# Residual state by fp32 transposes into the last product's accumulators, with new engine orders

## What was changed

In `rows_state` two products with the rounded identity `identr`, of `hTh` and of `hTl`, become one fp32 transpose of `hT` by the fp32 identity `ident`, written by TensorE into the same accumulator. It waits for `hT` in place of `identr`, and `identr` goes away. The queues of all four engines and the order in which the rotating accumulators are used are laid out anew; the operations in them are otherwise the same.

```diff
-            def rows_state(i, p, first):
+            def rows_state(i, p):
 
                 h, at = p // 2, FB[p // 2][p % 2]
-                if first and p == 0:
-                    pe.wait_ge(identr_made, 1)
                 pe.wait_ge(yn_ready[h], nth(i, NBLK * NC, (NBLK - 1) * NC + p % 2))
+                pe.wait_ge(h_ready[h], nth(i, (NBLK - 1) * NC, (NBLK - 1) * NC - 1))
                 for t in range(2):
                     tile = slice((2 * p + t) * P, (2 * p + t + 1) * P)
                     for c in range(NC):
-                        for n, state in enumerate((hTh, hTl)):
-                            pe.matmul(at[:, t * D + c * P:t * D + (c + 1) * P], state[c][:, tile], identr[:],
-                                      start=(t == 0 and c == 0 and n == 0), stop=False, skip_group_check=True)
+                        pe.matmul(at[:, t * D + c * P:t * D + (c + 1) * P], hT[c][:, tile], ident[:],
+                                  start=(t == 0 and c == 0), stop=False, is_transpose=True, skip_group_check=True)
```

TensorE's queue at the start and the end of a batch:

```diff
             def body(i, first, last):
-                project_k(i, 0, first, last)
                 first_high(i, 0, 0, first)
                 first_low(i, 0, 0)
+                project_k(i, 0, first, last)
                 first_high(i, 1, 0, first)
+                variance(i, 0, 0, first, last)
                 first_low(i, 1, 0)
                 project_k(i, 1, first, last)
-                variance(i, 0, 0, first, last)
-                variance(i, 1, 0, first, last)
                 project_k(i, 2, first, last)
                 spread_rstd(i, 0, 0, first, last)
                 project_k(i, 3, first, last)
+                variance(i, 1, 0, first, last)
                 spread_rstd(i, 1, 0, first, last)
...
-                rows_state(i, 1, first)
-                rows_state(i, 0, first)
-                attend(i, 3, first, last)
+                rows_high(i, 1, first)
                 rows_high(i, 0, first)
-                if not last:
-                    xt(i + 1, 0, 1, last)
+                rows_state(i, 2)
+                if not last:
+                    xt(i + 1, 1, 1, last)
+                rows_state(i, 3)
+                rows_low(i, 1)
                 rows_low(i, 0)
-                rows_state(i, 2, first)
-                rows_high(i, 1, first)
-                rows_state(i, 3, first)
+                rows_high(i, 2, first)
```

ScalarE's queue around the first block's gelu (`gelu(i, h, j, m)`: half h, block j, feature half m):

```diff
+                gelu(i, 0, 0, 0)
                 rb_copy(i, 1, 0, last)
-                gelu(i, 0, 0, 0)
                 g_higher(i, 0, 0, 0)
                 k_square(i, 3)
                 gelu(i, 0, 0, 1)
-                g_higher(i, 0, 0, 1)
                 gelu(i, 1, 0, 0)
                 gelu(i, 1, 0, 1)
+                g_higher(i, 0, 0, 1)
                 q_exp(i, 0, 0, last)
                 g_higher(i, 1, 0, 0)
                 g_higher(i, 1, 0, 1)
```

VectorE's queue at the end of a batch, where `finish` adds the FFN's accumulators to the result:

```diff
-                att_y(i, 2, last)
-                if not last:
-                    ln1_normalise(i + 1, 1)
-                if not last:
-                    xt_lower(dve, i + 1, 0, 0)
+                att_y(i, 3, last)
                 finish(i, 0)
-                att_y(i, 3, last)
+                finish(i, 1)
+                att_result(i, 2)
+                att_result(i, 3)
                 if not last:
                     xt_lower(dve, i + 1, 0, 1)
-                att_result(i, 2)
-                finish(i, 1)
-                att_result(i, 3)
+                if not last:
+                    xt_lower(dve, i + 1, 1, 0)
                 finish(i, 2)
                 finish(i, 3)
```

More of the change, by code:

```diff
@@ L32, in bank_uses @@
     uses = [
[2 rows of a table removed]
[2 rows of a table added]
         ("rs", 0, 1), ("var", 1, 1), ("rs", 1, 1), ("q", 1, 1), ("vk",), ("m",),
-        ("out", 0), ("var", 0, 2), ("out", 1), ("rs", 0, 2), ("xt", 0, 0), ("var", 1, 2),
-        ("out", 2), ("rs", 1, 2), ("out", 3), ("xt", 0, 1), ("xt", 1, 0), ("xt", 1, 1)
+        ("xt", 0, 0), ("out", 0), ("var", 0, 2), ("out", 1), ("rs", 0, 2), ("out", 2),
+        ("var", 1, 2), ("xt", 0, 1), ("out", 3), ("rs", 1, 2), ("xt", 1, 1), ("xt", 1, 0)
     ]
@@ L92, in block_kernel @@
         ident = sb("ident", [P, P])
-        identr = sb("identr", [P, P], F32R)
         head_mask = sb("head_mask", [P, P])
@@ L197, in block_kernel @@
         first_sums = sem("first_sums")
-        identr_made = sem("identr_made")
         xT_high, xT_low = sem("xT_high"), sem("xT_low")
@@ L384, in body @@
             def body(i, first, last):
+                add_squares(i, 0, 0)
                 base_x(i, 0, first)
-                add_squares(i, 0, 0)
+                ffn_root(i, 0, 0)
                 add_squares(i, 1, 0)
-                ffn_root(i, 0, 0)
+                base_x(i, 1, first)
                 ffn_root(i, 1, 0)
-                base_x(i, 1, first)
+                base_xn(i, 0, first)
                 g_lower(pool, i, 0, 0, 0)
@@ L393, in body @@
                 g_lower(pool, i, 1, 0, 0)
+                h_lower(pool, i, 0, 0, 0)
                 h_lower(pool, i, 0, 0, 1)
-                h_lower(pool, i, 0, 0, 0)
                 h_lower(pool, i, 1, 0, 0)
+                add_squares(i, 0, 1)
                 h_lower(pool, i, 1, 0, 1)
-                add_squares(i, 0, 1)
                 ffn_root(i, 0, 1)
                 add_squares(i, 1, 1)
[L401 to L406, removed]
                 if not last:
                     ln1_root(i + 1, 0)
+                ffn_root(i, 1, 1)
+                base_xn(i, 1, first)
+                g_lower(pool, i, 0, 1, 1)
+                g_lower(pool, i, 1, 1, 1)
+                g_lower(pool, i, 1, 1, 0)
+                if not last:
+                    ln1_root(i + 1, 1)
                 h_lower(pool, i, 0, 1, 1)
@@ L413, in body @@
                 add_squares(i, 1, 2)
-                if not last:
-                    ln1_root(i + 1, 1)
                 ffn_root(i, 1, 2)
                 ln2_root(i, 1)
+                ln2_root(i, 2)
+                g_lower(pool, i, 0, 2, 1)
                 g_lower(pool, i, 0, 2, 0)
-                g_lower(pool, i, 0, 2, 1)
+                g_lower(pool, i, 1, 2, 0)
                 g_lower(pool, i, 1, 2, 1)
-                g_lower(pool, i, 1, 2, 0)
-                ln2_root(i, 2)
                 ln2_root(i, 3)
@@ L531, in _ @@
             weights_high(1)
-            act.activation(identr[:], ident[:], ACT.Copy).then_inc(identr_made, 1)
             act.wait_ge(wp_folded, NC)
@@ L542, in body @@
             def body(i, first, last):
+                square(i, 0, 0, 0)
+                square(i, 0, 0, 1)
                 k_exp(i, 0, last)
-                square(i, 0, 0, 0)
-                k_square(i, 0)
-                square(i, 0, 0, 1)
                 square(i, 1, 0, 0)
                 square(i, 1, 0, 1)
+                k_square(i, 0)
                 k_exp(i, 1, last)
+                k_exp(i, 2, last)
                 k_square(i, 1)
-                k_exp(i, 2, last)
                 rb_copy(i, 0, 0, last)
@@ L568, in body @@
                 q_exp(i, 0, 1, last)
-                q_exp(i, 1, 0, last)
                 h_higher(i, 1, 0, 0)
                 h_higher(i, 1, 0, 1)
+                q_exp(i, 1, 0, last)
                 square(i, 0, 1, 0)
@@ L577, in body @@
                 gelu(i, 0, 1, 0)
+                g_higher(i, 0, 1, 0)
+                rb_copy(i, 1, 1, last)
                 gelu(i, 0, 1, 1)
-                rb_copy(i, 1, 1, last)
-                g_higher(i, 0, 1, 0)
                 g_higher(i, 0, 1, 1)
                 gelu(i, 1, 1, 0)
+                gelu(i, 1, 1, 1)
+                g_copy(i)
                 g_higher(i, 1, 1, 0)
-                g_copy(i)
+                g_higher(i, 1, 1, 1)
                 q_exp(i, 1, 1, last)
-                gelu(i, 1, 1, 1)
-                g_higher(i, 1, 1, 1)
                 h_higher(i, 0, 1, 0)
-                m_copy(i, last)
                 h_higher(i, 0, 1, 1)
                 h_higher(i, 1, 1, 0)
+                h_higher(i, 1, 1, 1)
+                m_copy(i, last)
                 square(i, 0, 2, 0)
-                h_higher(i, 1, 1, 1)
                 square(i, 0, 2, 1)
+                if not last:
+                    xt_copy(i + 1, 0, 0, last)
                 square(i, 1, 2, 0)
@@ L597, in body @@
                 rb_copy(i, 0, 2, last)
-                if not last:
-                    xt_copy(i + 1, 0, 0, last)
                 gelu(i, 0, 2, 0)
                 gelu(i, 0, 2, 1)
-                rb_copy(i, 1, 2, last)
                 g_higher(i, 0, 2, 0)
                 g_higher(i, 0, 2, 1)
-                gelu(i, 1, 2, 0)
-                gelu(i, 1, 2, 1)
-                g_higher(i, 1, 2, 0)
+                rb_copy(i, 1, 2, last)
                 if not last:
                     xt_copy(i + 1, 0, 1, last)
+                gelu(i, 1, 2, 0)
+                g_higher(i, 1, 2, 0)
+                gelu(i, 1, 2, 1)
```

(117 more changed lines are left out.)

## The computation

```python
xn = _layernorm(x, axis=-1)
x = x + attn(xn) + ffn(xn)

# attn: linear attention, 16 heads of depth 16
q, k, v = xn @ Wq + bq, xn @ Wk + bk, xn @ Wv + bv
q, k = elu(q) + 1, elu(k) + 1
k = k / sqrt(sum(k * k) + EPS)          # per head
out = ((q @ k.T) @ v) @ Wo + bo         # no softmax
y = xn + out
attn = layernorm(y) * gamma + beta

# ffn: three blocks on the state h, which begins as xn
for blk in range(3):
    y = linear(h, weights[2 * blk])     # dequantised weight plus LoRA
    y = gelu(layernorm(y) * ln_gamma + ln_beta)
    y = linear(y, weights[2 * blk + 1])
    h = y + h
```

## Baseline

| what | value |
|---|---|
| median of 3 runs | 685.94 us (684.26 to 689.07) |
| the profiled execution, time / span | 686.22 us / 684.0 us |
| PE busy | 629.1 us (92%) |
| PEld busy | 534.2 us (78%) |
| DVE busy | 496.7 us (73%) |
| POOL busy | 433.6 us (63%) |
| ACT busy | 423.0 us (62%) |
| chain of waits that ended last | PE 37%, POOL 25%, ACT 15%, issue 14%, DVE 5% |
| granted TensorE clock, mean | 0.975 |

### Profiler output for the unedited kernel

One profiled execution on the slowest core, in us unless ns is written; L12 is line 12 of the kernel. 1 busy time (PEld: TensorE's weight loads), 2 busy tenths in 40 slices (PEclk: granted clock), 3 DMA queues, 4 the chain that ended last, 5 costly groups with the idle time before them and its releaser, 6 DMA issues.

```text
span 684.0 us, 10506 instructions
## 1 busy us (share of the span) xinstructions
PE 629.1 (92%) x3564; PEld 534.2 (78%) x3564; DVE 496.7 (73%) x1096; ACT 423.0 (62%) x642; POOL 433.6 (63%) x359
## 2 busy tenths in 40 slices
PE   3749899989999899998999899998999899998997
PEld 2438688977799688986889788986889788996886
DVE  4273869966886958956787768957698668868377
ACT  0434774576755875675855866567855856557643
POOL 3834676657767586566866587656766577664754
PEclk9678999999999999999999999999999999999999
DMA  7400000110002000020002000030001100010001
GB/s 203 117 18 18 29 1 0 63 62 1 1 2 92 31 0 0 31 92 0 0 0 92 31 0 0 0 111 12 0 0 61 61 0 0 0 61 1 1 0 62
DMA packets 15154, 21.45 MB, mean 31 GB/s; under 512 B 7008, under 2 KB 11040, under 8 KB 15136
## 3 DMA queue, kind: packets, MB, share of 16 engines
q1 hardware_dynamic: 9136, 18.10, 7.7%
q10 hardware_dynamic: 6000, 3.11, 1.7%
HBM read 12.82 MB, written 8.39 MB: 31 GB/s over the span
## 4 chain that ended last, share of the span: by engine, by line
PE 37%; POOL 25%; ACT 15%; issue 14%; DVE 5%; ACTq 3%; POOLq 0%; DVEq 0%
PE bank L979 11%; POOL gl L243 8%; PE bank L985 6%; PE bank L1157 5%; ACT fw L467 4%; PE bank L1073 4%; POOL XNB L340 4%; POOL sqs L345 4%; POOL RES L332 3%; PE bank L1112 3%; POOL rsf L315 2%; PE bank L1099 2%; POOL rs L315 2%; ACT gh L472 2%; ACT L500 2%
## 5 line engine op out<-in xcount | busy, mean ns | idle before, releaser
L243 POOL TENSOR_TENSOR gl<-fw,gh 128x512 fp32r<-128x512 f32 x80 | 105.4, 1326 | 100.5 <-ACT gh L472 99.9
L457 ACT ACTIVATE fw<-bank,b1c 128x512 f32<-128x512 f32 x96 | 62.4, 684 | 75.8 <-PE bank L985 75.8
L345 POOL TENSOR_TENSOR sqs<-fw 128x512 f32<-128x512 f32 x48 | 61.3, 1278 | 42.6 <-ACT fw L457 42.6
L660 DVE SCALAR_TENSOR_TENSOR fw<-bank,b1c,rb 128x512 f32<-128x512 f32 x96 | 68.8, 745 | 22.5 <-ACT rb L463 22.5
L467 ACT ACTIVATE fw<-fw,lnb,lng 128x512 f32<-128x512 f32 x96 | 75.2, 807 | 12.0 <-DVE fw L660 11.7
L315 POOL TENSOR_TENSOR rsf<-vef,neghalf 128x4 f32<-128x4 f32 x48 | 55.8, 1167 | 31.9 <-DVE vef L654 30.7
L332 POOL TENSOR_TENSOR RES<-X,beta_r 128x1024 f32<-128x1024 f32 x16 | 45.2, 2826 | 32.9 <-DMA out_dram<-RES 25.8
L253 POOL TENSOR_TENSOR hTl<-hT,hTh 128x512 fp32r<-128x512 f32 x40 | 58.4, 1477 | 8.1 <-ACT hTh L476 8.1
L979 PE MATMUL bank<-gh,WTl 128*128 128x512 f32 x128 | 45.1, 434 | 19.1 <-ACT gh L472 19.1
L1112 PE MATMUL bank<-K,XN 128*128 128x256 f32 x256 | 61.9, 379 | 0.0
L1157 PE MATMUL bank<-M,qT 128*128 128x256 f32 x256 | 60.9, 381 | 0.0
(11 more groups left out here) (143 smaller groups left out, 1722.0 us busy)
## 6 DMA issues: line engine op xcount, KB each, us to landing
X<-in_L_attn_x_dram SPq DMA_DIRECT2D x16, 512.0 KB, 3.7
out_dram<-RES SPq DMA_DIRECT2D x16, 512.0 KB, 2.6
fw<-in_L_ffn_qweights_dram ACTq DMA_DIRECT2D x2, 512.0 KB, 14.2
hT<-in_L_ffn_qweights_dram ACTq DMA_DIRECT2D x1, 512.0 KB, 8.1
b_r<-in_L_ffn_biases_dram SPq DMA_DIRECT2D x1, 384.0 KB, 11.2
Wp<-in_L_attn_Wq_dram ACTq DMA_DIRECT2D x1, 256.0 KB, 6.3
Wp<-in_L_attn_Wk_dram ACTq DMA_DIRECT2D x1, 256.0 KB, 6.6
Wp<-in_L_attn_Wv_dram ACTq DMA_DIRECT2D x1, 256.0 KB, 7.6
```

The source lines that it names most:

```text
L243: engine.tensor_tensor(gl[:, h, m, :], fw[:, h, m, :], gh[:, h, m, :].bitcast(F32), ALU.subtract).then_inc(g_low[h][m], 1)
L345: pool.tensor_tensor(sqs[:, h, :], fw[:, h, 0, :], fw[:, h, 1, :], ALU.add).then_inc(sqs_ready[h], 1)
L457: act.activation(fw[:, h, m, :], FB[h][m][:], ACT.Square, bias=b1c[:, j, m:m + 1]).then_inc(sq_ready[h], 1)
L660: dve.scalar_tensor_tensor(fw[:, h, m, :], FB[h][m][:], b1c[:, j, m:m + 1], rb[:, h, :], ALU.add, ALU.mult).then_inc(yn_ready[h], 1)
```

## A guess before measuring

TensorE was taken as the limit, busy 76.95 us of an 80 us stretch. The transposes' 17.9 us would bring 685.9 us to 668, and 2 us from the new orders to 666 us, range 651 to 684 us.

## Timing with the edit

The kernel now needs 4.5% less time.

The kernel after took 655.21 us (median, 653.75 to 655.87) against 685.16 us (684.26 to 689.07) beside it: a ratio of 0.9549, 95% interval 0.9508 to 0.9591. That is 30 us less, inside the stated range. The profiled execution has a span of 652.6 us.

What follows compares the result with a forecast made beforehand.

Steps and rivals of the forecast that it cites:

- 17.9 us for the transposes: On TensorE: replacing the split identity products by fp32 transposes saves 17.9 us in eight batches.
- 2 us for the new orders: In the engines' queues: the new orders gain 2 us, an estimate with a wide spread.
- the stop for the second half's gelu: TensorE stands 1.89 us for the second half's gelu; the new orders leave this stop in part.
- the slow stretch behind it: Eight TensorE products behind the gelu's stop take 3.37 us, against 1.83 us elsewhere, at the lower level.
- one exponential remains ahead of the rounding: ScalarE's new order keeps the exponential of q between the gelus and the second half's rounding, so the stop partly stays.
- Net 2.24 us a batch: On TensorE: 32 split identity products, 3.64 us a batch, give way to 16 transposes, 1.40 us.
- the products follow each other without a gap, so this lies on the path: TensorE's identity products run without a gap, so the 2.24 us a batch removed there should leave the time.
- 3.4 us a batch, 27 us in all: Loss on TensorE from the gelu's stop and the slow products behind it: 3.4 us a batch, 27 us in all.
- The strongest way to the other side: One more TensorE stop with its slow stretch, 27 us, outweighs 17.9 us: 695 us; chance of over 1% slower 0.10.
- The shorter TensorE tail meets VectorE's queue: With fewer TensorE products, its shorter tail meets VectorE's queue; an earlier stop comes on top, ending at 695 us.

## Review

### Why the prediction was right, and its reasons wrong

The forecast time, 666 us with 651 to 684, held the measured 655.21. The sum behind it, 17.9 us for the transposes and 2 us for the new orders, did not: the first term was three times too large, the second more than ten times too small. That the two errors partly cancelled, and left the time inside the range, is luck.

**The main cause is the new orders.** With the orders alone and the split identity products kept, the kernel took 661.62 us where before took 687.93 and the full change 655.41 on the same chip: 26.3 us of the 32.5 are the orders', and the transposes bring 6.2 on top of them. I had counted 2 us for the orders. The sum named two losses, the stop for the second half's gelu and the slow stretch behind it, and then let nearly all of them stay because one exponential remains ahead of the rounding. It does remain, and the stop went all the same: ScalarE comes to these roundings sooner, 21.71 us after the batch's first product with the orders alone (375.96 less 354.25 us) in place of 23.41 (389.99 less 366.58), and TensorE stops earlier and shorter, 11.5 us in eight batches in place of 23.1 (19.1 of them for the gelu). That is 1.45 us a batch; the fifth batch became 3.05 us shorter (78.17 to 75.12), and the other 1.6 us is in starts of products that stand closer together, with no listed stop that names a cause. A batch's first block on TensorE fell from 27.01 to 25.30 us, the second and third together from 51.16 to 49.82 (orders alone).

**One stop is not one loss.** Moving that exponential behind the roundings, and nothing else, made the kernel slower, 695.00 against 688.47 us: the stop for the roundings fell from 19.1 to 4.0 us, and one of 17.1 us, for a remainder made by VectorE, appeared ten products later. The new first block's order on all four engines, with everything behind it old, gave 12 us (675.04 against 687.21); the old first block, put back into the full change, took away all of the gain (690.77 against 687.21), with a stop of 14.6 us for the remainders of x that VectorE's new order makes late. So the parts' gains do not add up: what an order is worth hangs on the queues that it meets. Which of their moves is indispensable was not taken further apart.

**"Net 2.24 us a batch" for the transposes was too large in price and wrong about the path.** I had 3.64 us for a batch's 32 identity products and 1.40 for the 16 transposes in their place. From start to start in the loop the 256 identity products took 28.1 us and the 128 transposes 14.2: 111 ns each with the changes of operand around them, not the 88 ns of four in a row. That makes 14 us off the queue, not 17.9. And off the queue was not off the time: in the old orders the transposes changed nothing (687.02 against 688.47 us). The step that failed is "the products follow each other without a gap, so this lies on the path". A gap-free stretch of TensorE is on the path only if whatever TensorE meets next is ready sooner as well. In the old orders a batch's third FFN block did become 1.8 us shorter, some 14 us in all; about 5 us came back as waits at the next batch's start, and some 8 us because a stretch behind the gelu's stop ran at 1.2 GHz in seven batches in place of two. The waits alone can take nearly all of it: the next batch's first products wait until VectorE has added the last accumulators to the result. With the first block's new order and no such stretch in the loop, the transposes gave 1.2 us (675.04 to 673.87): TensorE stopped there for 10.0 us in seven batches, and moving that one addition of VectorE ahead of the attention's result made the kernel 7.3 us faster (673.87 to 666.58). The full change has this move in its VectorE queue. What the transposes still lose there is a stop of 3.3 us for VectorE's normalised values and waits too short to be listed: the third block fell by 0.90 us a batch (25.57 to 24.67) where 14 us would have been 1.7.

**"3.4 us a batch, 27 us in all", for the gelu's stop and the slow products behind it, took one batch for eight.** The batch whose rows I read was one of two in which the products behind the stop ran partly at 1.2 GHz (4.41 us for the stretch); in another batch, behind a stop of the same 1.88 us, it took 2.84 us at the full clock. The stop itself was 2.4 us a batch with its smaller companion, 19.1 us; the slow stretches cost 3 us in all, not 12.

**The strongest way to the other side was seen rightly and mispriced.** "The shorter TensorE tail meets VectorE's queue" is what happened with the transposes in the old orders of the batch's end. It can give back what the shorter tail gained, and with the first block's new order it gave back nearly all by itself; that it would go beyond, to 695 us, would have needed one more stop with its slow stretch on top, and with the new orders TensorE's stops became shorter instead (15.0 us in all after, 23.1 before).

**Open:** why the slow stretch came in all but the first batch with the transposes alone, in two before, and in none with the old first block put back into the kernel after, where the stop was the same 19.2 us. The runs show that it cost some 8 us more in the first of these than in before; they do not show what selects the batch. Open too is where the part of the orders' gain lies that no listed stop accounts for.

### What to carry to other kernels

Before work is taken from a gap-free engine, read what that engine waits for next: if it is another engine's step in a fixed queue, the gain stops there until that step is moved too (here one addition of 0.68 us held 7 us). Judge a stop by what stands just behind it, not by its length, and move the queues of all engines that meet there together. And count a price that hangs on the granted clock in several batches before multiplying it.

### What the runs showed of the hardware

A VectorE step on 128x128 floats (`guess_off`, both tensors in SBUF) took 291 to 294 ns when no GpSimd operation was under way at its start, and 1,258 to 1,294 ns when one was: 16 and 8 of the 24 in the kernel before, 8 and 16 with the exponential moved. Each of the 24 slow ones met one of GpSimd's subtractions 152 to 197 ns behind its start, and ended 144 to 149 ns behind the GpSimd operation that it met (in the rows of that run 312.07 + 1.28 = 313.35 us beside 311.91 + 1.30 = 313.21). The Trainium skill, "GPSIMD Engine Reference", section "1. Specifications", lists GpSimd's SBUF interfaces as shared with VectorE, with contention for VectorE instructions that have two SBUF inputs. The trace agrees for this step, and shows that here the price is to wait the GpSimd operation out, up to 1.0 us. A second step of the kernel before fits: `K<-K,rk` (128x512) took 676 to 682 ns 24 times and 1,397 to 1,404 ns the 8 times that GpSimd's `hTl` was under way at its start. A third did not slow: `RES<-Y,rs,RES`, with two tensors in SBUF as well, took at most 482 ns in all 64 cases, 31 of them with one of GpSimd's small `rs` or `rsf` operations under way.

An fp32 transpose into an accumulator that later products add to costs TensorE one instruction; the fp32 products of the same kernel show twice as many matmul records as the program has (384 for 192 of `mean_w`), the transposes one each (128).

The same stop of 1.9 us was followed by 1.2 GHz in some batches and by 2.4 GHz in others.
